# GpSimd takes small attention work from VectorE, transfers are reordered, block scores move: a language-model tower on one core

**Profile.** How to read it: one execution, slowest core, us unless ns; L and a number is a source line. 1 busy time by engine, 2 the same in 40 slices (tenths; PEclk the granted TensorE clock), 3 DMA queues, 4 the chain that set the end, 5 groups by cost and what they waited for, 6 DMA issues and landing times.

```text
span 921.1 us, 16537 instructions
## 1 busy us (share of the span) xinstructions
PE 789.0 (86%) x6059; PEld 446.5 (48%) x6059; DVE 686.0 (74%) x2229; ACT 454.0 (49%) x890; POOL 164.8 (18%) x168
## 2 busy tenths in 40 slices
PE   5787988989999999999999849939428969899997
PEld 4553443333343333333334749936425655775553
DVE  6896479979999999999970554423999999452665
ACT  1474521868887888788788206712212224133000
POOL 6844020000000000000100060062130343213000
PEclk9999965989999999999999959978756567779999
DMA  3520215511111111111102013110000000100000
GB/s 115 127 32 1 53 38 91 198 39 27 24 24 24 23 24 24 23 24 25 25 17 96 1 47 83 36 48 13 2 0 2 1 2 1 47 1 0 12 12 23
DMA packets 29856, 32.42 MB, mean 35 GB/s; under 512 B 9216, under 2 KB 23312, under 8 KB 28816
## 3 DMA queue, kind: packets, MB, share of 16 engines
q1 hardware_dynamic: 28240, 28.22, 12.2%
q0 software_dynamic: 1536, 3.15, 1.2%
HBM read 16.74 MB, written 5.37 MB: 24 GB/s over the span
## 4 chain that ended last, share of the span: by engine, by line
PE 59%; DVE 25%; POOL 5%; DMA 3%; issue 3%; ACT 3%; SPq 2%; DVEq 0%; ACTq 0%; POOLq 0%
PE banks L1590 14%; PE banks L1577 12%; PE banks L1952 6%; PE banks L1476 6%; DVE s_mq L975 3%; DVE s_normed L1272 3%; DVE s_normed L1278 3%; PE banks L1720 2%; PE banks L1729 2%; PE banks L1492 2%; PE banks L1366 2%; DVE s_w_rwkv L1267 2%; DVE s_w_rwkv L1275 2%; DVE s_w_rwkv L1281 2%; POOL s_vals L480 2%
## 5 line engine op out<-in xcount | busy, mean ns | idle before, releaser
L975 DVE TENSOR_REDUCE s_mq<-banks 128x1 f32<-128x512 f32 x512 | 314.0, 681 | 17.0 <-PE banks L1476 15.6
L707 ACT ACTIVATE s_probs<-banks 128x512 f32<-128x512 f32 x344 | 186.4, 596 | 65.0 <-PE banks L1577 48.6
L1476 PE MATMUL banks<-s_kstack,s_qmax 64*128 64x512 f32 x512 | 202.1, 483 | 13.5 <-DVE s_mq L975 10.0
L1577 PE MATMUL banks<-s_qexp,s_kstack 64*128 64x512 f32 x512 | 189.3, 460 | 2.0 <-DMA s_qexp<-slots_out 2.0
L1577 PEld LDWEIGHTS banks<-s_qexp,s_kstack 64*128 64x128 f32 x512 | 78.3, 189 | 108.4 <-ACT s_probs L707 59.7
L1590 PE MATMUL banks<-s_probs,s_vals 128*32 128x256 f32 x1376 | 112.4, 399 | 1.6 <-ACT s_scratch L683 0.4
L707 ACT ACTIVATE s_scratch<-banks 128x512 f32<-128x512 f32 x168 | 91.2, 596 | 18.4 <-PE banks L1577 10.3
L1476 PEld LDWEIGHTS banks<-s_kstack,s_qmax 64*128 64x128 f32 x512 | 83.5, 197 | 33.3 <-DVE s_mq L975 26.4
L1492 PE MATMUL banks<-s_ident 128*128 128x128 f32 x434 | 64.4, 313 | 36.0 <-DMA s_vals<-slots_out,s_slot 13.4
L1492 PEld LDWEIGHTS banks<-s_ident 128*128 128x128 f32 x434 | 61.8, 227 | 39.7 <-issue 25.8
L1366 PE MATMUL banks<-s_ident,s_scratch 128*128 128x128 f32 x160 | 31.1, 347 | 44.7 <-POOL s_scratch L505 27.2
(11 more groups left out here) (287 smaller groups left out, 1225.5 us busy)
## 6 DMA issues: line engine op xcount, KB each, us to landing
s_scratch<-in_moe_w SPq DMA_DIRECT2D x2, 2048.0 KB, 10.2
slots_in<-in_zrow SPq DMA_DIRECT2D x16, 92.0 KB
slots_out<-s_scratch SPq DMA_DIRECT2D x11, 128.0 KB, 1.8
s_scratch<-in_pe SPq DMA_DIRECT2D x1, 1024.0 KB, 4.8
s_kstack<-s_fill SPq DMA_DIRECT2D x2, 512.0 KB, 9.3
s_qmax<-s_qhi SPq DMA_DIRECT2D x16, 64.0 KB, 1.9
s_qmax<-s_qlo SPq DMA_DIRECT2D x32, 32.0 KB, 2.0
s_qmax<-s_qhi SPq DMA_DIRECT2D x32, 32.0 KB, 2.0
```

The lines of the kernel that those rows point to most:

```text
L707: act.activation(prob(m)[:, h, :], ring(score_slot(u, k, h)), ACT.Exp, scale=HD ** -0.5).then_inc(s["ring_out"], 1)
L975: dve.tensor_reduce(mq[:, 2 * t + h, kq:kq + 1], mbank(m), AX.X, ALU.max).then_inc(s["mxr_done"], 1)
L1476: pe.matmul(mbank(m), QM[u % 2][head_rows(h), t * P:(t + 1) * P], KST[head_rows(h), u % PAIRS, kq * CT:(kq + 1) * CT], start=True, stop=Tr ...
L1577: pe.matmul(ring(r), KST[head_rows(h), u % PAIRS, k * P:(k + 1) * P], QE[u % 2][head_rows(h), :], start=True, stop=True, tile_position=(64 ...
```

**Old kernel.**

| what | value |
|---|---|
| median of three runs | 921.88 us (921.49 to 923.06) |
| the profiled execution | 922.84 us, its span 921.1 us |
| PE, DVE, ACT, POOL busy over the span | 86%, 74%, 49%, 18% |
| 300 to 350 us (inside the attention): PE, DVE, ACT, POOL busy | 48.69, 49.19, 41.97, 0.00 us |
| 160 to 165, 175 to 180, 185 to 190 us: DMA share, GB/s | 0.06 and 13; 1.00 and 429; 0.20 and 54 |
| granted TensorE clock, 140 to 160, 165 to 185, 190 to 195 us | 0.50, 1.00, 0.52 |
| a maximum (L975), an exponential (L707) | 0.68 us, 0.60 us |
| POOL: pow of 128x4 (L421), sum of 128x512 (L468) | 1.04 us, 1.28 us |

**Reference program.**

```python
h = tok(x)                                   # embedding, one sequence of T = 2048, D = 128
h = h + rwkv(layernorm(h))
h = h + ffn0(layernorm(h))                   # third layer, below
h = h + block_attn(layernorm(h))             # fourth layer, below
h = h + ffn1(layernorm(h))

def ffn0(x):                                 # 8 heads of 16, 8 experts
    q, k, v = x @ Wq + bq, x @ Wk + bk, x @ Wv + bv
    attn = softmax(einsum('bqhd,bkhd->bhqk', q, k) / sqrt(16))
    t = layernorm(x + einsum('bhqk,bkhd->bqhd', attn, v) @ Wo + bo)
    probs = softmax(t @ gate_W + gate_b)
    ...                                      # each token's best expert: gelu(t @ W1 + b1) @ W2 + b2
    return out * max(probs)

def block_attn(x):                           # 32 windows of 64 tokens, 8 heads
    q, k, v = split(x @ w_qkv, 3)
    scores = q @ k.T * 128 ** -0.5 + local_bias + sigmoid(gate) * global_bias(mean(q), mean(k))
    ...                                      # keep the 44 largest of 64, softmax
    return attn @ v @ w_out + b_out
```

**Change tried.**

`negated` keeps on VectorE only the reduction of the maxima (which now have two buffers) and the transpose (`turned`), with four maxima of the unit after next between the two; GpSimd copies the high part and subtracts for the low part. GpSimd also takes `normalize` (its reciprocal as a power of -1) for all units but the last, and `normed3` for the first three chunks. On SyncE the maxima of unit 0 are issued ahead of the key stacks of pairs 2 and 3, and the expert weights go in 8 pairs of pieces, one pair per unit from unit 1 on. In the fourth layer `window_scores(0)` comes right after `queries_keys(0)`, six filler matmuls go, and all four transposed token tiles share bank 7, each waiting for the copy of the one before.

```diff
@@ -117,7 +117,8 @@
         VN = sb("negmean", [P, 2, TPC])
         FILL = sb("fill", [P, 2, P])
         NB = sb("nbias", [P, 4, TILES])
-        mq = sb("mq", [P, 8, 4])
+        mq = sb("mq", [P, 2, 8, 4])
+        mone = sb("minusone", [P, 8])
         nm = sb("nm", [P, 8])
         cw = sb("cw", [P, TILES, E0])
         gt = [sb(f"gt{i}", [P, TILES, E0]) for i in range(4)]
...
@@ -331,9 +332,8 @@
                 if c >= 1:
                     sp.wait_ge(kst_in[1], 80 * c)
                 key_stack(1, ch(c), kst_in[1])
-            for j in range(2, PAIRS):
-                key_stack(j, slice(0, T), kst_in[j])
             max_rows(0)
+            key_stack(2, slice(0, T), kst_in[2])
             for u in range(UNITS):
                 if u + 1 < UNITS:
                     sp.wait_ge(s["st_done"], 2 * TILES * u)
@@ -345,16 +345,20 @@
                 if u + 1 < UNITS:
                     max_rows(u + 1)
                 if u == 0:
+                    key_stack(3, slice(0, T), kst_in[3])
+                if u == 1:
                     sp.wait_ge(s["kpair0_in"], 80 * CHUNKS)
                     sp.wait_ge(kst_in[1], 80 * CHUNKS)
                     for j in range(2, PAIRS):
                         sp.wait_ge(kst_in[j], 80)
                     sp.wait_ge(s["vals_ready"], CHUNKS)
-                    sp.dma_start(SS[:, 0:E0 * FF], A["moe_w1"]).then_inc(s["w_moe"], 16)
-                    sp.dma_start(SS[:, 2 * SW:2 * SW + E0 * FF], A["moe_w2"]).then_inc(s["w_moe"], 16)
                     sp.wait_ge(s["z_ready"], CHUNKS)
                     for half in range(2):
                         sp.dma_start(BT[half * WS:(half + 1) * WS, :, :], A["lb"]).then_inc(s["w_lb"], 16)
+                if 1 <= u <= E0:
+                    e = slice((u - 1) * FF, u * FF)
+                    sp.dma_start(SS[:, e], A["moe_w1"][:, e]).then_inc(s["w_moe"], 16)
+                    sp.dma_start(SS[:, 2 * SW:][:, e], A["moe_w2"][:, e]).then_inc(s["w_moe"], 16)
                 sp.dma_start(xs[u * XS // UNITS:(u + 1) * XS // UNITS, :],
                              A["zrow"].to_broadcast([XS // UNITS, D])).then_inc(s["xs_zero"], 16)
 
@@ -421,6 +425,7 @@
                     pool.tensor_tensor(RA[k][:, tl(c)], ve[:, 0, :], nh[:, 0:TPC], ALU.pow).then_inc(s["ln_rstd"], 1)
 
             step(pool.memset(nh[:, :], -0.5))
+            step(pool.memset(mone[:, :], -1.0))
             pool.wait_ge(s["w_idx"], 16)
 
             def halved_bias(c):
@@ -461,13 +466,47 @@
                 pool.wait_ge(s["xh3_ready"], c + 1)
                 pool.wait_ge(s["t4_done"], c + 1)
                 pool.tensor_tensor(X[:, tl(c), :], X[:, tl(c), :], rows_over("bof", TPC), ALU.add).then_inc(s["xb_ready"], 1)
-            for c in range(CHUNKS):
-                if c < CHUNKS - 1:
-                    pool.wait_ge(s["ring_out"], projected_slot(c) + 1)
-                    pool.wait_ge(s["xb_ready"], c + 1)
-                    pool.tensor_tensor(tokv(4)[:, tl(c), :], tokv(4)[:, tl(c), :], X[:, tl(c), :],
-                                       ALU.add).then_inc(s["y_ready"], 1)
-                rstd(3, c)
+            def negated(u):
+                pool.wait_ge(s["max_ready"], u)
+                pool.wait_ge(s["nm_ready"], u)
+                nmv = nm[:, :].rearrange("p (t h) -> p h t", h=2)
+                hi, lo = AM[:, 0, :, 0, :], AM[:, 0, :, 1, :]
+                step(pool.tensor_copy(hi, nmv))
+                pool.tensor_tensor(lo, nmv, hi.bitcast(f32), ALU.subtract).then_inc(s["am_ready"], 1)
+
+            def normalize(u):
+                pool.wait_ge(s["ring_out"], dsum_slot(u) + 1)
+                o = DS.rearrange("p (t h e) -> p t h e", t=TPC, h=2)
+                den = oden[:, 0, 0:2 * TPC].rearrange("p (t h) -> p t h", h=2)
+                step(pool.tensor_tensor(den, o[:, :, :, HD], mone[:, :].rearrange("p (t h) -> p t h", h=2), ALU.pow))
+                j = u % PAIRS
+                pool.tensor_tensor(tokv(6)[:, 0:TPC, 2 * j * HD:2 * (j + 1) * HD].rearrange("p t (h d) -> p t h d", h=2),
+                                   o[:, :, :, 0:HD], den.unsqueeze(3).to_broadcast([P, TPC, 2, HD]),
+                                   ALU.mult).then_inc(s["on_ready"], 1)
+
+            def residual2(c):
+                pool.wait_ge(s["ring_out"], projected_slot(c) + 1)
+                pool.wait_ge(s["xb_ready"], c + 1)
+                pool.tensor_tensor(tokv(4)[:, tl(c), :], tokv(4)[:, tl(c), :], X[:, tl(c), :],
+                                   ALU.add).then_inc(s["y_ready"], 1)
+
+            def normed3(c):
+                pool.wait_ge(s["ln_rstd"], 3 * CHUNKS + c + 1)
+                for t in range(c * TPC, (c + 1) * TPC):
+                    ins = pool.tensor_scalar(X[:, t, :], tokv(4)[:, t, :], MV[3][:, t, 0:1], RA[3][:, t:t + 1], ALU.subtract, ALU.mult)
+                ins.then_inc(s["xh4_ready"], 1)
+
+            for u in range(UNITS):
+                if u >= 1:
+                    normalize(u - 1)
+                if u + 1 < UNITS:
+                    negated(u + 1)
+                if u >= PAIRS and u % PAIRS == 1:
+                    rstd(3, u // PAIRS - 1)
+                    normed3(u // PAIRS - 1)
+                if u >= PAIRS and u % PAIRS == 0:
+                    residual2(u // PAIRS - 1)
+            rstd(3, CHUNKS - 1)
 
             pool.wait_ge(s["xs_zero"], 16 * UNITS)
             pool.wait_ge(s["slot_ready"], 1)
@@ -756,7 +795,7 @@
 
             def tokens_out(c):
                 act.wait_ge(s["t6_done"], c + 1)
-                act.activation(S[5][:, ch(c)], B[c if c < 3 else 7], ACT.Copy).then_inc(s["x2T_ready"], 1)
+                act.activation(S[5][:, ch(c)], B[7], ACT.Copy).then_inc(s["x2T_ready"], 1)
 
             def qk_out(c):
                 for k in range(4):
@@ -972,7 +1011,7 @@
                         m = u * 32 + 2 * i + h
                         dve.wait_ge(s["mxp_done"], m + 1)
                         kq, t = divmod(i, TPC)
-                        dve.tensor_reduce(mq[:, 2 * t + h, kq:kq + 1], mbank(m), AX.X,
+                        dve.tensor_reduce(mq[:, u % 2, 2 * t + h, kq:kq + 1], mbank(m), AX.X,
                                           ALU.max).then_inc(s["mxr_done"], 1)
 
 
@@ -1032,15 +1071,19 @@
 
             ON = tokv(6)
 
-            def negated(u):
-                dve.wait_ge(s["mxr_done"], 32 * (u + 1))
-                step(dve.tensor_reduce(nm[:, :], mq[:, :, :], AX.X, ALU.max, negate=True))
-                if u >= 2:
-                    dve.wait_ge(s["mx_out"], 16 * (u - 1))
+            def negated():
+                dve.wait_ge(s["mxr_done"], 32)
+                step(dve.tensor_reduce(nm[:, :], mq[:, 0, :, :], AX.X, ALU.max, negate=True))
                 nmv = nm[:, :].rearrange("p (t h) -> p h t", h=2)
                 hi, lo = AM[:, 0, :, 0, :], AM[:, 0, :, 1, :]
                 step(dve.tensor_copy(hi, nmv))
                 step(dve.tensor_tensor(lo, nmv, hi.bitcast(f32), ALU.subtract))
+
+            def turned(u):
+                if u >= 1:
+                    dve.wait_ge(s["am_ready"], u)
+                if u >= 2:
+                    dve.wait_ge(s["mx_out"], 16 * (u - 1))
                 dve.transpose(AMT[:, u % 2, :].bitcast(f32), AM[:, :, :, :, :].rearrange("p z h l t -> p (z h l t)").bitcast(f32)).then_inc(s["nm_ready"], 1)
 
             def normalize(u):
@@ -1067,21 +1110,23 @@
                 dve.wait_ge(s["ln_rstd"], 3 * CHUNKS + q + 1)
                 normed(3, q, X, tokv(4), RA[3], s["xh4_ready"])
 
-            negated(0)
+            negated()
+            turned(0)
             maxes(1, 0, AHEAD)
             for u in range(UNITS):
                 more = u + 1 < UNITS
                 if more:
                     maxes(u + 1, AHEAD, 16)
-                    negated(u + 1)
-                if u >= 1:
-                    normalize(u - 1)
+                    dve.wait_ge(s["mxr_done"], 32 * (u + 2))
+                    dve.tensor_reduce(nm[:, :], mq[:, (u + 1) % 2, :, :], AX.X, ALU.max, negate=True).then_inc(s["max_ready"], 1)
+                if u + 2 < UNITS:
+                    maxes(u + 2, 0, 2)
+                if more:
+                    turned(u + 1)
                 if u >= PAIRS and u % PAIRS == 1:
                     stats3(u // PAIRS - 1)
-                if u >= PAIRS and u % PAIRS == 2:
-                    normed3(u // PAIRS - 1)
                 if u + 2 < UNITS:
-                    maxes(u + 2, 0, AHEAD)
+                    maxes(u + 2, 2, AHEAD)
             normalize(UNITS - 1)
             projected(CHUNKS - 1)
             stats3(CHUNKS - 1)
@@ -1168,7 +1213,7 @@
             step(dve.tensor_scalar(gpm[:, :, :], gpm[:, :, :], 1.0 / G1, None, ALU.mult))
             step(dve.tensor_tensor(twice[:, :], ID[:, 0:WS], ID[:, WS:2 * WS], ALU.add))
 
-            dve.wait_ge(s["w_moe"], 32)
+            dve.wait_ge(s["w_moe"], 32 * E0)
             dve.wait_ge(s["sc_in"], 16 * 3 * TPC)
```

(11 more changed lines are left out.)

**Estimate beforehand.** The prediction took the attention loop's TensorE, VectorE and ScalarE as almost full, VectorE losing the race whenever it has small work. Savings of 11 + 5.5 + 2 + 2.5 = 21 us took 921.9 to 901 us, 893 to 912 in 8 of 10 cases.

**Outcome.** Run time went down by 1.5%.

| what | before | after |
|---|---|---|
| median | 921.68 us (4 runs, 920.17 to 923.06) | 905.57 us (4 runs, 902.81 to 907.22) |
| ratio | | 0.9845, 95% interval 0.9808 to 0.9882 |
| the profiled execution, its span | 922.84, 921.1 us | 902.81, 901.0 us |
| PE, DVE, ACT, POOL busy | 86%, 74%, 49%, 18% | 86%, 74%, 50%, 23% |

A forecast was written before the change was run, and what follows sets the result against it.

The forecast's parts named there:

- Hand-over: Attention loop: VectorE keeps of the small work one reduction, the transpose and the statistics, GpSimd takes the rest; 11 us saved.
- Expert weights in pieces: Attention loop: the 4 MB of expert weights no longer land ahead of a query stack TensorE waits for; 5.5 us back.
- First maxima sent ahead of the key stacks: Start of the attention: first maxima leave sooner, but 17 maxima issued ahead still hold TensorE; 2 of about 6 us won.
- Block scores moved ahead of the second projections: Block layer: window scores go ahead of the second projections, which are pushed back in turn; about 2.5 us stay.
- The way to the other side: Attention loop: late GpSimd makes VectorE wait some 2 us more than saved in 15 units; 942 us; slower given 0.07.

**Why the forecast of 901 us held, and which of its terms were off.**

The forecast was 901 us, 893 to 912; measured were 905.57 us, 16.1 below the kernel before where 21 were forecast. The main cause of the gain is the one that was named first: VectorE's amount of work set the length of a unit of the attention (one of 16 parts: a chunk of queries and a pair of heads), and GpSimd, idle there, took part of it. With that work back on VectorE and all else of the change kept the kernel took 916.09 us, 10.5 more; the hand-over to GpSimd alone, on the kernel before, took 909.26 against 920.94, 11.7 less. TensorE's own work is now what fills a unit: plain units last 20.25 us, against the forecast's estimate of 20.3 us for that work and 20.8 us before, and TensorE is busy for 305.5 of the 308 us from 180 to 488 us.

Term by term:

- *Hand-over, forecast at 11 us (11.4 by its own counts).* VectorE's small work goes to GpSimd. Right in its mechanism and near in size: 10.5 us by undoing it, 11.7 by doing it alone. In the traces of the kernels before and after, the units other than the second are together 14.3 us shorter; 4.4 us of that (three units with layer-norm statistics, 23.41 against 21.96 us) are TensorE at a lower granted clock after a wait of 1.2 us, which does not come back when the same work returns to VectorE beside the new transfers. The forecast gave a plain unit 0.3 us, one with statistics 1.8 and one with normalization 1.2; the traces gave 0.5, 2.5 (with the clock) and 1.5.
- *Expert weights in pieces, forecast at 5.5 us.* Right: the second unit, which had waited for a query stack behind 4 MB of weights, fell from 26.40 to 20.26 us, 6.1 us. With the 4 MB whole again and issued one unit later, TensorE waited 3.79 us in the third unit, ran on at half clock, and the kernel took 912.67 us, 7.1 more. It is the bytes ahead of the query stack, not the order of SyncE's issues, that held it up.
- *First maxima sent ahead of the key stacks, forecast at 2 us net of 6.* Less than half of it came. The first exponential did come 2.0 to 2.4 us sooner after the transpose of the maxima (9.46 us in each of five traces with the new order, 11.49 to 11.87 in three with the old). Of this 0.6 to 1.0 us were left at the first attended sum. TensorE's granted clock rose no sooner after the transpose than in the kernel before (within 160 to 162 us there, 162 to 164 here, with the transpose 1.67 us later), so the steps that were won ran at half clock, 1.2 of 2.4 GHz.
- *Block scores moved ahead of the second projections, forecast at 2.5 us.* This is the step that missed most. From the last gather to the first biased score the two traces of the kernel before took 21.96 and 21.97 us, a third trace with the old block layer 21.36, and five with the new one 20.84 to 21.68, on average 21.13 against 21.76: 0.6 us. The forecast said that the second projections would be pushed back in turn, but priced it too low. They took 3.80 us in all three traces with the old block layer (granted clock 1.00 in the kernel before) and 5.72 to 6.69 us in the five with the new one, and now stand on the chain; in the new kernel the granted clock was 0.50 from 614 to 618 us, where they start. That is 1.9 to 2.9 us that the forecast did not have. Neither the block layer nor the order of the first maxima was undone alone.
- *The way to the other side, 942 us: GpSimd hands its part back late and VectorE waits 2 us a unit.* It did not come. GpSimd's pow took 1.65 us for 128x8 elements, not the 1.04 us read from 128x4, and its four normalizations 3.14 us against 1.1 on VectorE; but the split of the maxima, for which VectorE does wait, takes 0.4 us and was ready 1.8 us early. With the four covering maxima moved behind the transpose, VectorE waited 0.57 us per hand-over and the loop of the trace was 4.4 us longer, far from 2 us a unit; the times (906.20 against 905.57 us) do not show it.

The shortfall from 21 us lies outside the hand-over. All of the change but the hand-over gained 6.2 us by the medians (916.09 against 922.24; 2.4 to 8.4 by the interval of the ratio), where the forecast had 10. The two profiled spans differ by 20.1 us, near the forecast's 21, but by luck in part: there the hand-over gave 14.3 in place of 11 and made up for what the first maxima and the block scores lacked.

The rival reading, that the unbroken gap of small work and not its amount costs the time, is partly true. With the same work on VectorE but split by maxima into three gaps the kernel took 911.83 us: 4.3 us less than in one gap, and still 6.3 us more than with GpSimd. So of 10.5 us some 6 are amount and some 4 arrangement.

Two parts of the difference between the profiles belong to no term. At the transpose of the first maxima the new kernel's profiled execution is 1.67 us behind, and its expert layer took 1.39 us longer than before. Over all eight traces that transpose started between 144.09 and 146.72 us, the new order of transfers giving both 144.12 and 146.72, and the six other traces took 72.8 to 73.2 us in the expert layer, about the 72.8 of before. In both places TensorE's granted clock was lower than in the kernel before. How an execution comes to that is open, and so is why the clock fell in the old units with statistics and not in those with the work put back.

That a small transfer waits for the bytes issued before it agrees with the Trainium skill, page "DMA: Bandwidth & Descriptors", section "Queues, rings and completion order": descriptors are consumed in ring order on each DMA engine, and SyncE's transfers share one ring per engine. The trace agrees: the query stack's copy took 7.80 us behind 4 MB, and 1.9 us is the median of such copies in the new kernel.

**What to carry to other kernels.**

Where two engines are both nearly full, count the work per period on each, small instructions and their gaps included; what an idle engine takes over is worth the difference down to the next engine's limit (here from 20.8 to 20.25 us for a plain unit), even if that engine is two or three times slower at it. Give each hand-over cover (here four maxima, 2.5 us, over a hand-over that otherwise cost VectorE 0.57 us of waiting), and break up what small work must stay. Send bulk loads in pieces behind the small transfers that something waits for, and price a wait of TensorE with the slow steps that follow it: here waits of 3.1 and 3.8 us cost 6 and 7. When a step moves ahead, price what it pushes back at the lower clock too: here the second projections took 5.72 us in place of 3.80.

**What the runs showed of the hardware.**

GpSimd slowed VectorE early in the kernel and did not in the attention. Early in the kernel before, two VectorE sums of 512 columns, both inputs in SBUF, once beside a GpSimd instruction of four columns and once beside one of 512 (timeline, both engines):

```profile
59.68 0.69 DVE L913 TENSOR_TENSOR s_scratch<-s_scratch 128x512 f32<-128x512 f32 x1
59.76 0.70 POOL L408 TENSOR_SCALAR s_ve<-s_mv 128x4 f32<-128x4 f32 x1
...
62.63 2.25 POOL L432 TENSOR_TENSOR s_resid<-s_resid,s_normed 128x512 f32<-128x512 f32 x1
63.85 1.58 DVE L913 TENSOR_TENSOR s_scratch<-s_scratch 128x512 f32<-128x512 f32 x1
```

VectorE's 0.69 us became 1.58, GpSimd's 1.28 for a sum of that size in the attention 2.25. The maxima have one input, in PSUM, and beside GpSimd's pow and product they keep their pace (the new kernel, VectorE and GpSimd):

```profile
326.79 4.38 DVE L1014 TENSOR_REDUCE s_mq<-banks 128x1 f32<-128x512 f32 x7 [0.31 <-PE banks L1521]
```

```profile
326.79 1.64 POOL L481 TENSOR_TENSOR s_oden<-s_scratch,s_minusone 128x8 f32<-128x8 f32 x1 [15.12 <-ACT s_scratch L733]
328.51 0.40 POOL L483 TENSOR_TENSOR s_scratch<-s_scratch,s_oden 128x128 f32<-128x128 f32 x1
```

Seven maxima took 4.38 us with GpSimd idle, too. This agrees with the Trainium skill, page "SBUF — State Buffer", section "SBUF: two separate sides": the port pair that VectorE and GpSimd share is an exclusive lock, taken by a VectorE instruction with two SBUF inputs against a GpSimd instruction that reads SBUF. By these rows the attention was a good place for GpSimd's work; the early layer, where VectorE sums tiles in SBUF, looks like a worse one, which was not tried.

The granted clock differed between executions of the same instructions. Ahead of the attention, in steps that the change leaves as they were, TensorE idled alike between 70 and 72 us in both profiles (0.51 and 0.53 us busy), and then its clock stayed at full in one and fell to half in the other:

```profile
72.00:74.00 2.00, 1.36 (x3) 0.68 (x4) 1.97 (x6) 0.20 (x1) 1.84 (x4) 1.00 0.00 0
74.00:76.00 2.00, 2.00 (x6) 0.66 (x5) 1.10 (x6) 1.47 (x3) 1.75 (x4) 1.00 0.00 0
```

```profile
72.00:74.00 2.00, 1.34 (x3) 0.79 (x4) 1.97 (x6) 0.17 (x1) 1.84 (x4) 0.91 0.00 0
74.00:76.00 2.00, 2.00 (x3) 0.62 (x2) 1.12 (x6) 0.98 (x2) 1.75 (x4) 0.50 0.00 0
```

The first pair is the kernel before. In the new one the projections that followed took 5.41 us in place of 3.90 on the chain of waits, and the next step on it started 1.5 us later (78.78 against 77.25 us).
